# Gates, expert placement and output projection rearranged in a fused decoder block

### What is the reference?

```python
# attention, for each batch element: 16 heads of 32
scores = q @ k.T / sqrt(32); probs = softmax(scores); ctx = probs @ v
x = x + concat(ctx) @ Wo.T + bo
# routing of N = 4096 tokens, E = 8 experts, K = 2
probs = softmax(layernorm(x) @ Wr + br)
gates, ids = top_k(probs, 2)
cap = ceil(1.2 * N / E)                      # 615
order = lexsort((-flat_g, flat_ids))         # of each expert the highest gates first
rank = arange(N * 2) - starts[s_ids]; valid = rank < cap
# the valid tokens of each expert are gathered, sent through its two layers, and added, times the gate
h = silu(xg @ W1 + b1); y[disp_tok] += (h @ W2 + b2) * disp_g
```

### What does the change do?

It does three kinds of things. In the attention, the first half of the output projection goes to the other PSUM bank (psQ) and waits for its operand part by part; scores(1, 1) is issued ahead of it; the next context is loaded, and the residual rows stored, later in the DMA queue's order; x2(0) and q_f(6) change places with neighbours. In the routing, the gates of row tiles 0 to 25 are worked out in the last full attention body, and written over the logits; the experts' phase does the six tiles that are left, ScalarE makes most of the copies, the search's small matmuls take fp32r operands, the thresholds are spread by one transpose instead of through digits, and slots are made for expert 0 first and for the others after its list.

```diff
+class Gates:
...
+    def shifted(self):
+        self.did(self.dve.tensor_reduce(self.m, self.lg, AX.X, ALU.max))
+        self.did(self.dve.tensor_tensor(self.p, self.lg, self.over(self.m), ALU.subtract))
+
+    def shares(self):
+        self.did(self.dve.tensor_reduce(self.s, self.p, AX.X, ALU.add))
+        self.did(self.dve.reciprocal(self.r, self.s))
+        self.did(self.dve.tensor_tensor(self.p, self.p, self.over(self.r), ALU.mult))
...
+    def top(self, p, sel):
+        self.did(self.dve.tensor_reduce(self.g, p, AX.X, ALU.max))
+        self.did(self.dve.tensor_tensor(sel, p, self.over(self.g), ALU.is_equal))
+        self.did(self.dve.scalar_tensor_tensor(out=sel, in0=sel, scalar=-float(self.NE), in1=self.io, op0=ALU.mult, op1=ALU.add))
+        self.did(self.dve.tensor_reduce(self.i, sel, AX.X, ALU.min))
+        self.did(self.dve.tensor_tensor(sel, sel, self.over(self.i), ALU.is_equal))
+
+    def first(self):
+        self.top(self.p, self.one)
+
+    def second(self):
+        self.did(self.dve.scalar_tensor_tensor(out=self.p2, in0=self.one, scalar=-2.0, in1=self.p, op0=ALU.mult, op1=ALU.add))
+        self.top(self.p2, self.two)
+        self.did(self.dve.tensor_tensor(self.one, self.one, self.two, ALU.add))
+        self.did(self.dve.tensor_tensor(self.lg, self.p, self.one, ALU.mult))
+
+
+EARLY = 26
...
+        ione, grows = sb("ione", [P, NE], I32), sh.raw[:, 4 * EARLY * NE:(4 * NE + 5) * EARLY]
+        gate_step, gate_exp, done_rows = rstd, xnT_hi, B - 1
...
+        def o_bank(t):
+            return psV if t else psQ
...
-                if prev2:
-                    sp.wait_ge(x2_s, 2 * (b - 1))
-                    sp.dma_start(y_v[b - 2], xres[:]).then_inc(x2_st, 16)
+                if second(b):
+                    next_context(b)
                 if cur:
-                    if not last(b) and not first(b):
-                        next_context(b)
...
+                        if prev2 and n == 0:
+                            sp.wait_ge(x2_s, 2 * (b - 1))
+                            sp.dma_start(y_v[b - 2], xres[:]).then_inc(x2_st, 16)
+                    if not last(b) and not first(b) and not second(b):
+                        next_context(b)
...
                     if i == KD:
                         pe.wait_ge(cx_lo, KD * b + KD)
+                        if prev2:
+                            pe.wait_ge(x2_s, 2 * (b - 2) + 1)
...
                     if t:
-                        pe.wait_ge(x2_s, 2 * (b - 2) + 1)
+                        pe.wait_ge(cf_s, 2 * KD * (b - 1))
+                    elif cur:
+                        pe.wait_ge(qk_f, U * b + KD)
                     else:
-                        pe.wait_ge(co_lo, KD * (b - 1))
+                        pe.wait_ge(v_cp, 2 * B)
+                        wait(pe, x2_s, 2 * (b - 2))
                     c = slice(t * P, t * P + P)
                     for kk in range(KD):
-                        mm = split_mm(psV[:], co_h[:, kk, c], co_l[:, kk, c], w_h[3][:, kk, :], w_l[3][:, kk, :],
+                        if not t:
+                            pe.wait_ge(co_lo, KD * (b - 2) + kk + 1)
+                        mm = split_mm(o_bank(t)[:], co_h[:, kk, c], co_l[:, kk, c], w_h[3][:, kk, :], w_l[3][:, kk, :],
                                       kk == 0, kk == KD - 1)
                     mm.then_inc(o_mm, 1)
...
                 if prev:
                     turned(0, 0)
+                if prev:
+                    scores(1, 1)
                 if prev2:
                     out_proj(0)
                 if prev:
-                    scores(1, 1)
                     turned(0, 1)
                 if prev2:
                     out_proj(1)
...
+                if cur:
+                    q_f(6)
                 if prev2:
                     act.wait_ge(r_tp, b - 1)
                     copy(xn3T, psT[:], r_cp)
-                if cur:
-                    q_f(6)
...
+                if last(b):
+                    act.wait_ge(gate_step, done_rows + 2)
+                    ex = sh.raw[:, 0:EARLY * NE]
+                    act.activation(ex, ex, ACT.Exp).then_inc(gate_exp, 1)
...
+            def did(ins):
+                ins.then_inc(gate_step, 1)
+                made[0] += 1
+                dve.wait_ge(gate_step, done_rows + made[0])
+
+            early = Gates(dve, did, lg, iof, 0, EARLY, sh.raw, grows)
...
                     row_max(1, 0)
                 if prev2:
                     ctx_lo(b - 2, KD - 1)
-                    x2(0)
                 if prev:
                     row_max(1, 1)
                 if prev2:
+                    x2(0)
                     x2(1)
...
+                if last(b):
+                    dve.wait_ge(cx_lo, KD * B)
+                    dve.wait_ge(setup, MADE + 2)
+                    dve.wait_ge(lg_s, X - 2)
+                    early.shifted()
...
+                if last(b):
+                    dve.wait_ge(gate_exp, done_rows + 1)
+                    early.shares()
+                    early.first()
                 if prev2:
...
                     ins.then_inc(lg_s, 1)
+                if last(b):
+                    early.second()
...
+        late, late_rows = rest[:, 2048 - 4 * (T - EARLY) * NE:2048], rb("late_rows", [P, 5 * (T - EARLY)])
...
+        gate = lg[:].rearrange("p (t e) -> p e t", e=NE)
...
+        psR = psH[1][:, 0:P]
+        psA0 = psH[0][:, 0:2 * T].rearrange("p (a t) -> p a t", a=2)
...
-            pe.wait_ge(gate_s, 1)
+            pe.wait_ge(exp_s, 3)
 
 
             for t in range(TH):
+                if t == EARLY - TH:
+                    pe.wait_ge(gate_s, 1)
                 mm = pe.transpose(psG[:, t * P:(t + 1) * P], copies[:, t, :], ident[:])
                 if (t + 1) % (TH // 2) == 0:
                     mm.then_inc(gt_mm, 1)
+            pe.wait_ge(made, MADE + 1)
             for rd in range(ROUNDS):
 
                 pe.wait_ge(cn_s, rd + 1)
                 if rd == ROUNDS - 1:
-                    pe.matmul(psD, groups[:], counts[:], start=True, stop=True).then_inc(gr_mm, 1)
+                    pe.matmul(psD, groups_r[:], counts[:], start=True, stop=True).then_inc(gr_mm, 1)
                     continue
-                pe.matmul(psD, groups[:], counts[:], start=True, stop=False)
+                pe.matmul(psD, groups_r[:], counts[:], start=True, stop=False)
                 pe.wait_ge(sign_s, 3 * rd + 4)
-                pe.matmul(psD, groups[:], counts_a[:], start=False, stop=True).then_inc(gr_mm, 1)
+                pe.matmul(psD, groups_r[:], counts_a[:], start=False, stop=True).then_inc(gr_mm, 1)
...
             pe.wait_ge(th_s, 1)
-            pe.matmul(psC, ones[:], digits[:].rearrange("p a e -> p (a e)"), start=True, stop=True).then_inc(th_mm, 1)
+            pe.transpose(psR, th1[:].bitcast(F32).broadcast_to([P, P]), ident[:]).then_inc(th_mm, 1)
...
             pe.wait_ge(pre_s, 2)
-            pe.matmul(psA, below_b[:], both[:], start=True, stop=False)
-            pe.matmul(psA, ones_b[:], upto[:], start=False, stop=True)
-            pe.matmul(psC[:, 0:NE], ones_b[:], upto[:, 0, :, T - 1], start=True, stop=True).then_inc(mm_s, 1)
+            pe.matmul(psA0, below_b[:], both0[:], start=True, stop=False)
+            pe.matmul(psA0, ones_b[:], upto0[:], start=False, stop=True)
+            pe.matmul(psC[:, 0:1], ones_b[:], upto0[:, 0, T - 1:T], start=True, stop=True).then_inc(mm_s, 1)
...
+            def place_rest():
+
+                pe.wait_ge(pre_s, 4)
+                pe.matmul(psA, below_b[:], both[:], start=True, stop=False)
+                pe.matmul(psA, ones_b[:], upto[:], start=False, stop=True)
+                pe.matmul(psC[:, 0:NE], ones_b[:], upto[:, 0, :, T - 1], start=True, stop=True).then_inc(mm_s, 1)
...
             make_list(0)
-            busy(36)
+            busy(12)
+            place_rest()
+            busy(24)
...
             act.wait_ge(ch_s, 2)
+            ex = late[:, 0:(T - EARLY) * NE]
             act.activation(ex, ex, ACT.Exp).then_inc(exp_s, 1)
+            for h, n in enumerate((TH, EARLY - TH)):
+                act.activation(copied(h)[:, 0:n], spread(h, 0, n), ACT.Copy).then_inc(exp_s, 1)
...
-            lgv = lg[:].rearrange("p (t e) -> p t e", e=NE)
-            did(dve.tensor_reduce(m[:], lgv, AX.X, ALU.max))
-            did(dve.tensor_tensor(ex, lgv, over_e(m[:]), ALU.subtract))
-            dve.wait_ge(made, 1)
-            did(dve.tensor_copy(iof[:], ione[:]))
...
+            tail = Gates(dve, did, lg, iof, EARLY, T, late, late_rows)
+            tail.shifted()
             dve.wait_ge(exp_s, 1)
+            tail.shares()
+            tail.first()
+            tail.second()
+            did(dve.tensor_copy(copied(1)[:, EARLY - TH:], spread(1, EARLY - TH, TH)))
             dve.sem_inc(gate_s, 1)
...
-            for i, (op, by) in enumerate(((ALU.logical_shift_right, 16), (ALU.bitwise_and, 0xffff))):
```

(132 more changed lines are left out.)

26 lines of the change are left out of this document (10 added, 16 removed).

### What does the profiler show before the change?

The page is one execution under the profiler, slowest core; times in us unless marked ns, Lnnn a source line. Parts: engine busy times, 40 slices in busy tenths (PEclk is TensorE's granted clock), DMA queues, the critical chain, the costliest instruction groups (busy, mean ns, idle before and its releaser), DMA issues. The chain is left out here.

```text
span 2543.8 us, 48007 instructions
## 1 busy us (share of the span) xinstructions
PE 2405.9 (95%) x16982; PEld 2125.6 (84%) x16983; DVE 1493.3 (59%) x2591; ACT 1213.7 (48%) x1949; POOL 655.1 (26%) x1045
## 2 busy tenths in 40 slices
PE   6999999999997899999999993799999999999998
PEld 5999999999996688888888873588888888888887
DVE  6877888888884566666666666533343343333432
ACT  6655655665652444444444443234444343434342
POOL 3211211211114444445354421203030221303031
PEclk9999999999999999999999995799999999999999
DMA  4111111111115665666656542324152433424230
GB/s 133 41 40 41 49 39 49 41 39 52 38 39 171 174 188 174 182 185 169 195 154 188 165 112 95 95 82 111 67 144 69 110 91 120 105 74 111 79 95 21
DMA packets 237795, 262.28 MB, mean 103 GB/s; under 512 B 71258, under 2 KB 161370, under 8 KB 237521
## 3 DMA queue, kind: packets, MB, share of 16 engines
q1 hardware_dynamic: 196400, 237.48, 31.4%
q0 software_dynamic: 41120, 21.67, 4.6%
HBM read 183.73 MB, written 68.80 MB: 99 GB/s over the span
## 5 line engine op out<-in xcount | busy, mean ns | idle before, releaser
L2687 DVE TENSOR_TENSOR d_h_l<-d_hf,d_h_h 128x616 fp32r<-128x616 f32 x124 | 99.2, 800 | 389.5 <-ACT d_h_h L2484 389.5
L2384 PE MATMUL d_psH<-d_xgT_h,d_w_l 128*128 128x308 f32 x1024 | 314.7, 307 | 3.5 <-ACT d_hf L2536 2.1
L2536 ACT ACTIVATE d_hf<-d_psH,d_b1c 128x308 f32<-128x308 f32 x256 | 130.9, 518 | 385.8 <-PE d_psH L2386 384.9
L2385 PE MATMUL d_psH<-d_xgT_l,d_w_h 128*128 128x308 f32 x1024 | 311.5, 304 | 0.0
L2386 PE MATMUL d_psH<-d_xgT_h,d_w_h 128*128 128x308 f32 x1024 | 311.3, 304 | 0.0
L439 PE MATMUL a_psP<-s_xnT_h,s_w_l 128*128 128x256 f32 x1024 | 297.4, 290 | 7.2 <-ACT a_zs L691 2.7
L440 PE MATMUL a_psP<-s_xnT_l,s_w_h 128*128 128x256 f32 x1024 | 290.7, 284 | 0.0
L441 PE MATMUL a_psP<-s_xnT_h,s_w_h 128*128 128x256 f32 x1024 | 290.3, 283 | 0.0
L2346 POOL DMA_INDIRECT out_dram<-d_ob,d_to x35 | 91.7, 2620 | 596.9 <-ACT d_ob L2553 588.4
L2384 PE MATMUL d_psO<-d_w_h,d_h_l 128*123 128x512 f32 x620 | 244.2, 394 | 0.0
L2385 PE MATMUL d_psO<-d_w_l,d_h_h 128*123 128x512 f32 x620 | 244.0, 394 | 0.0
(11 more groups left out here) (450 smaller groups left out, 6145.4 us busy)
## 6 DMA issues: line engine op xcount, KB each, us to landing
d_w<-in_W_dram SPq DMA_DIRECT2D x64, 1024.0 KB, 6.4
b_qst<-qs_d SPq DMA_DIRECT2D x48, 512.0 KB, 6.5
b_kst<-ks_d SPq DMA_DIRECT2D x96, 256.0 KB, 4.0
s_raw<-in_x_dram SPq DMA_DIRECT2D x16, 512.0 KB, 3.6
s_xres<-in_x_dram SPq DMA_DIRECT2D x16, 512.0 KB, 3.6
x_d<-s_xres SPq DMA_DIRECT2D x16, 512.0 KB, 2.8
s_raw<-in_ctxT_dram SPq DMA_DIRECT2D x16, 512.0 KB, 9.4
b_xa<-x_d SPq DMA_DIRECT2D x16, 512.0 KB, 7.4
```

Source lines behind the costliest of these rows:

```text
L2384: pe.matmul(out, lo_w, hi_x, start=first, stop=False)
L2385: pe.matmul(out, hi_w, lo_x, start=False, stop=False)
L2536: act.activation(hf[:, m % 2, n * HALF:(n + 1) * HALF], psH[n][:, 0:HALF], ACT.Silu, bias=b1c[par][:, m:m + 1]).then_inc(silu_s, 1)
L2687: dve.tensor_tensor(out, a, b_, ALU.subtract).then_inc(done, 1)
```

### How long did it take before?

| what | value |
|---|---|
| time, median of 3 runs | 2545.57 us |
| the profiled execution: its own time | 2546.36 us |
| the profiled execution: span of the trace | 2543.8 us |
| TensorE matmul busy | 2405.9 us (95%) |
| VectorE busy | 1493.3 us (59%) |
| ScalarE busy | 1213.7 us (48%) |
| GpSimd busy | 655.1 us (26%) |

### What was expected?

Attention and experts were taken as bound by TensorE, the routing between by a serial VectorE chain; 10 + 8 + 2.5 + 4.7 - 1.5, about 23.5 us off 2545.6, gave 2522 us, range 2513 to 2533.

### Did it help?

The kernel now needs 1.3% less time.

The changed kernel takes 2511.84 us (median of four runs, 2510.38 to 2514.7) where the kernel before takes 2545.17 us beside it (four runs, 2542.55 to 2547.0). The ratio is 0.9871, with a 95% interval of 0.9854 to 0.9888: 33.3 us faster.

What follows compares the result with a forecast made beforehand.

Steps and rivals of the forecast that it cites:

- the account of the routing: Stretch between attention and experts: TensorE waits for a serial VectorE chain; cuts of 8, 2.5 and 4.7 us come off the time.
- the attention's term: Output projection's first half in 14 bodies: hiding TensorE's wait, 0.84 us each, saves up to 12 us, counted as 10.
- the early gates: Last full attention body: about 7.5 us of added VectorE work, partly filling 5.14 us of idle, delays it 1.5 us.
- a danger: Context load queued behind key loads: landing late, GpSimd delays the maxima, 3 us in 13 bodies, 39 us, about 2561 us.
- TensorE's only repeated one: In the attention, the output projection's wait for the context's low part: 5.9 us in seven bodies, no other repeated wait.
- the gates: Routing, first gate operation to search start, 15.4 us: six tiles in place of 32 leave about 7.4 us, saving 8.
- the ten rounds of the search: VectorE idles 0.95 us a round for two small matmuls; fp32r ones return some 0.25 us each, 2.5 in all.
- the way from the search to the list: Search end to expert 0's list, 9.3 us: without digits and for one expert about 4.6, so 4.7 us saved.
- The other experts' slots: After expert 0's list: some 6 us of VectorE work, held by the idle 6.29 us ahead of 1619.45.

### Why the prediction came out 10 us too high

The forecast was 2522 us and about 23.5 us of gain; measured are 2511.84 us and 33.3 us of gain. The direction and the account of the routing held. The step that failed is the attention's term: a wait of TensorE for the output projection's operand was read as 0.84 us in each body and counted with 10 us in 14 bodies, and it cost 1.18 us in each, 18.1 us by its own run.

**The main cause of the gain.** By the traces what lies ahead of the routing ends 19.0 us earlier (the first gate operation of the routing starts at 1521.78 us instead of 1540.80), and the routing up to expert 0's token list is 15.8 us shorter (44.65 us instead of 60.47). The forecast had 8.5 us for the first (10 less 1.5 for the early gates) and 15.2 us for the second. So the attention is where it went wrong: its bodies follow each other after 43.02 us instead of 44.5. The largest single part of the gain is the output projection, which no longer makes TensorE wait: 18.1 us.

**The term that was mis-sized: the output projection.** With the projection alone put back the changed kernel took 2529.98 us: it is worth 18.1 us, 1.18 us in each of the 14 bodies (16.5 us) and the rest outside of them or within the scatter of the runs. The wait row counts only the idle time behind the modelled end of the last matmul. By the starts of matmuls the projection's first half came 0.98 us too late, the next matmul 0.11 us after that, and at the second half another 0.1 us was lost: 1.2 us. The 0.98 are the row's 0.82 us and 0.16 us of lost overlap: a group of four matmuls recorded as 0.64 us long is followed after 0.48 us in the stream. The Trainium skill says (TensorE: Matmul & The Clock Gate, section "Step-by-step: what each phase is for") that the drain of one matmul overlaps the fill of the next, and that an isolated matmul can't hide its drain. The trace agrees with it in these 0.16 us; no run here tells drain and fill apart.

**The term that was left out: the DMA order.** The new order was taken as a danger only, because the context load now goes behind the key loads: 39 us and 2561 us on the other side. That danger didn't come, the bodies are an even 43.02 us apart. But without the new order the new projection would have been a loss: with the old DMA order alone put back the kernel took 2576.51 us, 64.7 us more than as changed and 31 us more than the kernel before. The staging buffer of the k projections is free only when the store of two tiles ago has landed, and behind the residual store and the context load that took 10.9 us instead of 6.7; TensorE then waited 3.1 us in each steady body, and the granted clock went to its lower level behind the wait, by estimate another 1.7 us. The body grew by 4.8 us. What the parts are worth depends on each other (projection and DMA order are those of the kernel before or of the changed one; the last column is TensorE's wait for that staging buffer from 860 to 1520 us):

| kernel | projection | DMA order | time | from body to body | the wait |
|---|---|---|---|---|---|
| before | before | before | 2545.17 us | 44.5 us | 1.2 us in 4 places |
| all attention parts put back | before | before | 2539.65 us | 45.1 us | 11.7 us in 13 |
| projection put back | before | changed | 2529.98 us | 44.2 us | 0.2 us in 1 |
| DMA order put back | changed | before | 2576.51 us | 47.8 us | 40.2 us in 13 |
| changed | changed | changed | 2511.84 us | 43.02 us | none |

```profile
PE b_psQ L1300 <- ACT b_t_l L1699: 1.2, 4, 0.5
```

```profile
PE b_psQ L1355 <- ACT b_t_l L1754: 11.7, 13, 2.9
```

These are the waits of the table's first two kernels. The forecast called the projection's wait TensorE's only repeated one; this one was there too, but at 1.2 us in all it gave no warning of what it would become. The old DMA order costs 64.7 us with the new projection, and 9.7 us with the old one (ScalarE's swap is put back there too). The other way round, under the old DMA order the new projection makes the kernel 35.2 us slower (2574.87 us against 2539.65, ScalarE's swap put back in both). No sum of single parts gives that, and none was forecast. As a gain over the kernel before the order is small: the bodies are 44.2 us apart with the projection alone put back, 0.3 us less than before, some 4 us in 13 bodies. That is a difference of two kernels which also differ in gates and routing, not a run of its own. The attention's 19.0 us are then made up of 16.5 for the projection and some 4 for this, less 0.8 and 1.6 us that are told below under the early gates; about 1 us is left without a cause.

**ScalarE's swap of q_f(6)** was given no term, and has none: with it alone put back the kernel took 2512.24 us.

**The early gates** were given 1.5 us of delay in the last full body, and cost 0.8 us. But 1.6 us more were lost between the last output projection and the routing, where the granted clock went down sooner. The windows of the changed kernel (from and to, length, then busy us of TensorE, its weight loads, VectorE, ScalarE and GpSimd, the granted clock, DMA share, GB/s):

```profile
1502.40:1507.40 5.00, 3.18 (x18) 2.19 (x11) 3.69 (x6) 0.51 (x1) 0.00 (x0) 0.92 0.00 0
1507.40:1513.50 6.10, 4.76 (x27) 3.92 (x25) 3.17 (x10) 1.02 (x1) 0.69 (x1) 0.78 0.45 172
```

and of the kernel before, over the same work:

```profile
1523.00:1528.00 5.00, 3.18 (x20) 2.14 (x13) 3.89 (x6) 0.51 (x1) 0.00 (x0) 1.00 0.00 0
1528.00:1533.00 5.00, 3.18 (x26) 2.75 (x24) 3.46 (x11) 1.02 (x1) 0.69 (x1) 1.00 0.54 210
1533.00:1540.80 7.80, 5.55 (x24) 5.05 (x24) 0.72 (x5) 1.02 (x1) 0.04 (x1) 0.53 0.18 67
```

In both the clock falls from the upper level (2.4 GHz) to the lower (1.2 GHz) before the routing starts, with TensorE busy 3.18 us in the 5 us shown first; the changed kernel's does so some 6 us sooner in the same work, in its last output projection, whose matmuls go from 0.40 to 0.62 us. It isn't a fixed price: in the profiled run with ScalarE's order put back the last output projection began at 1506.11 us, as here (1506.07), and the routing at 1520.50 us, 1.3 us earlier.

**The routing's terms** were each off by 0.7 to 1.4 us, and their errors cancel: the gates saved 6.6 us instead of 8 (8.8 us stay, not 7.4), the ten rounds of the search 3.8 instead of 2.5 (a guess that no row of the kernel before gives; VectorE's idle time ahead of the count fell from 0.95 to 0.55 us in each), and the way from the search to the list 5.4 instead of 4.7. The other experts' slots were to take some 6 us of VectorE and hide in 6.29 us of idle time; their work was 5.3 us, but with 2.89 us of waiting for TensorE's sums, which the forecast left out, they held VectorE 8.2 us, and the first gathered rows came 1.9 us late. By the first matmul of expert 0, 1.6 us of that were back, and the granted clock was higher from there on. Windows of the first 21 us of the experts, of the changed kernel:

```profile
1586.48:1607.48 21.00, 18.03 (x112) 15.82 (x113) 12.60 (x15) 10.29 (x14) 0.00 (x0) 1.00 0.46 141
```

and of the kernel before:

```profile
1619.45:1640.45 21.00, 17.84 (x102) 15.06 (x103) 10.89 (x14) 9.76 (x13) 0.00 (x0) 0.92 0.47 144
```

The first matmul of expert 0 starts 34.6 us earlier (1590.94 us instead of 1625.50), and the span is 35.0 us shorter: behind the routing little more is won or lost.

**What stays open.** With all of the attention's program as before, and only the gates and the routing changed, the bodies took 45.1 us and not the 44.5 us of the kernel before, and the kernel 2539.65 us; the key stores land 0.4 to 0.6 us later there. A pad of 32 bytes that restores the alignment of the buffers didn't change it (2542.1 us beside a kernel before of 2546.76), and nothing else was tried. So the routing's 15.8 us rest on the two traces and on the same 44.67 us in that run, not on a time of their own. Nor were the parts of the projection's change (the order of scores(1, 1) and x2(0), the second bank, the wait part by part) run separately.

### What carries over to other kernels?

Size a repeated stall of TensorE by the starts of the matmuls around it, not by the row of waits alone: here the row had 0.84 us and the stall cost 1.18. A small store whose buffer is soon wanted again belongs ahead of large transfers in the same queue, and what it costs behind them must be looked at again whenever the work around it gets faster (9.7 us became 64.7 us). Parts of a change to the same loop don't add, so a single part's worth holds only beside the others: the new projection gained 18.1 us with the new DMA order and lost 35.2 us with the old one.

### What did the runs show of the hardware that was not expected?

From the issue of a key store to the copy that waits for its buffer were 6.7 us, or 10.9 us with a residual store and a context load of 0.5 MB each in the queue ahead of it, and that was enough to stretch a body from 43.0 to 47.8 us, by more than the 4.2 us of delay. About a third of that stretch, by estimate, was the granted clock, which fell behind a wait of TensorE of some 3 us (0.91 and 0.75 in the two 5 us windows from the wait on). The same store behind the same transfers took 7.8 us in the kernel before, and 8.2 us with all attention parts put back.

The granted clock of the attention's ending differed at nearly the same work: 0.78 in a stretch of 6 us where the kernel before had 1.00. The kernel with ScalarE's order put back has the changed kernel's ending; from the same start of the last output projection it reached the routing 1.3 us sooner. One or two microseconds at such a place can't be forecast from the rows of one run.
